# Five pairs of node blocks of a graph layer multiplied by seven half products

### What does this kernel compute?

```python
# x [4096, 512], adj [4096, 4096] and weight [512, 512], bias [512]: all float32
support = jnp.matmul(x, weight)
output = jnp.matmul(adj, support)
x = layernorm(x + output + bias, axis=-1)      # eps 1e-5, no scale, no shift
```

### What does the change do?

Five of the twelve pairs (pieces 9, 11, 13, 15 and 17) are multiplied by a scheme of Strassen's kind. A pair is a product of a 2x2 array of quarters (two node blocks by two halves of the features) with another (two node blocks by two halves of the rows); plainly it takes eight half products, here seven, over eight sums and differences of quarters. Two of the eight are made by GpSimd, six by VectorE in three instructions; the sums are then split into high and low parts like the data. Four of the seven products are collected apart, over all five pairs, in the accumulator `acc`; they are joined once in `joined`, and each feature block of the aggregate is the sum of its accumulator and of `joined`, made by VectorE before it is split. Only the last pair is now taken feature block by feature block. The ring of split parts is 44 half blocks long (32 before), and the weight and the residual rows are loaded and split one piece later. The host lays out the five pairs in the order of the scheme.

```diff
+SEVEN = "SWSWSWSWSWSS"
+COLUMNS = {"O": 4, "s": 4, "S": 8, "W": 14}
-WEIGHT_AFTER = 12
-RESIDUAL_AFTER = 15
+PART_QUARTERS = 44
+BLOCK_QUARTERS = 4
+SUMS = 8
+LAST_PIECE = len(PIECES) - 1
+LAST_MAIN = LAST_PIECE - 1
+WEIGHT_AFTER = 13
+RESIDUAL_AFTER = 16
...
+SEVEN_ORDER = [(0, X, 1), (0, X, 0), (0, ADJ, 0), (1, X, 0), (1, ADJ, 0), (1, X, 1), (1, ADJ, 1), (0, ADJ, 1)]
...
+            def edges(i):
+
+                w = SEVENTHS.index(i)
+                s = sums[:, w % 2]
+                if w > 1:
+                    pool.wait_ge(sums_lo_ready, w - 1)
+                pool.wait_ge(landed[i], DMA)
+                nc.gpsimd.tensor_tensor(s[:, 2:3], raw_quarters(i, 0, 1), raw_quarters(i, 5, 6),
+                                        ALU.add).then_inc(edges_ready, 1)
+                nc.gpsimd.tensor_tensor(s[:, 3:4], raw_quarters(i, 6, 7), raw_quarters(i, 7, 8),
+                                        ALU.subtract).then_inc(edges_ready, 1)
...
+                    if HOMES[i][1] is not None:
+
+                        act.wait_ge(pieces_multiplied, HOMES[i][1] + 1)
+                    if kind == "W":
+                        nc.scalar.activation(quarters(hi, i, 0, 6), raw_quarters(i, 1, 7), ACT.Copy).then_inc(hi_ready, 1)
+                    else:
+                        nc.scalar.activation(quarters(hi, i, 0, COLUMNS[kind]), raw_piece(i), ACT.Copy).then_inc(hi_ready, 1)
+                if KINDS[i - 1] == "W":
+
+                    w = SEVENTHS.index(i - 1)
+                    act.wait_ge(differences_ready, w + 1)
+                    act.wait_ge(edges_ready, 2 * w + 2)
+                    act.wait_ge(corners_ready, w + 1)
+                    act.wait_ge(crossed_ready, w + 1)
+                    nc.scalar.activation(quarters(hi, i - 1, 6, 14), sums[:, w % 2], ACT.Copy).then_inc(sums_hi_ready, 1)
...
+            act.wait_ge(w_lo_ready, 1)
+            act.wait_ge(part_products_complete, 1)
+            nc.scalar.activation(joined[:, 0:2, 0:HALF], part_products[:, 0], ACT.Copy).then_inc(first_product_copied, 1)
+
             for f in range(FBLOCKS):
-                act.wait_ge(agg_complete, f + 1)
-                nc.scalar.activation(agg_hi[:, f], agg[:, f], ACT.Copy).then_inc(agg_hi_ready, 1)
+                act.wait_ge(joined_added, f + 1)
+                nc.scalar.activation(agg_hi[:, f], joined[:, f], ACT.Copy).then_inc(agg_hi_ready, 1)
...
+                elif kind == "W":
+
+                    w = SEVENTHS.index(i)
+                    s = sums[:, w % 2]
+                    if w > 1:
+                        dve.wait_ge(sums_lo_ready, w - 1)
+                    dve.wait_ge(landed[i], DMA)
+                    nc.vector.tensor_tensor(s[:, 0:2], raw_quarters(i, 0, 3, 2), raw_quarters(i, 1, 8, 6),
+                                            ALU.subtract).then_inc(differences_ready, 1)
+                    dve.wait_ge(differences_ready, w + 1)
+                    nc.vector.tensor_tensor(s[:, 4:6], raw_quarters(i, 5, 7), s[:, 0:2], ALU.add).then_inc(corners_ready, 1)
+                    dve.wait_ge(hi_ready, i - OPENING + 1)
+                    low(quarters(lo, i, 0, 6), raw_quarters(i, 1, 7), quarters(hi, i, 0, 6)).then_inc(lo_ready, 1)
+                    dve.wait_ge(corners_ready, w + 1)
+                    nc.vector.tensor_tensor(s[:, 6:8], raw_quarters(i, 3, 5), s[:, 4:6],
+                                            ALU.subtract).then_inc(crossed_ready, 1)
                 else:
                     dve.wait_ge(hi_ready, i - OPENING + 1)
-                    nc.vector.tensor_tensor(lo[:, part], raw[:, source], hi[:, part].bitcast(FP32),
-                                            ALU.subtract).then_inc(lo_ready, 1)
+                    low(quarters(lo, i, 0, COLUMNS[kind]), raw_piece(i),
+                        quarters(hi, i, 0, COLUMNS[kind])).then_inc(lo_ready, 1)
+                if KINDS[i - 1] == "W":
+                    w = SEVENTHS.index(i - 1)
+                    dve.wait_ge(sums_hi_ready, w + 1)
+                    low(quarters(lo, i - 1, 6, 14), sums[:, w % 2], quarters(hi, i - 1, 6, 14)).then_inc(sums_lo_ready, 1)
...
+            upper, lower = joined[:, 0:2], joined[:, 2:4]
+            left_half, right_half = slice(0, HALF), slice(HALF, FEATURES)
+            dve.wait_ge(part_products_complete, 1)
+            dve.wait_ge(first_product_copied, 1)
+            nc.vector.tensor_tensor(lower[:, :, right_half], upper[:, :, left_half], part_products[:, 2],
+                                    ALU.add).then_inc(base_ready, 1)
+            dve.wait_ge(base_ready, 1)
+            nc.vector.tensor_tensor(upper[:, :, right_half], lower[:, :, right_half], part_products[:, 1],
+                                    ALU.subtract).then_inc(upper_right_ready, 1)
+            nc.vector.tensor_tensor(lower[:, :, left_half], lower[:, :, right_half], part_products[:, 3],
+                                    ALU.subtract).then_inc(lower_left_ready, 1)
+            dve.wait_ge(upper_right_ready, 1)
+            dve.wait_ge(lower_left_ready, 1)
+            nc.vector.tensor_tensor(lower[:, :, right_half], lower[:, :, left_half], part_products[:, 1],
+                                    ALU.subtract).then_inc(lower_right_ready, 1)
+
+            dve.wait_ge(lower_right_ready, 1)
             for f in range(FBLOCKS):
+                dve.wait_ge(agg_complete, f + 1)
+                nc.vector.tensor_tensor(joined[:, f], agg[:, f], joined[:, f], ALU.add).then_inc(joined_added, 1)
                 dve.wait_ge(agg_hi_ready, f + 1)
-                nc.vector.tensor_tensor(agg_lo[:, f], agg[:, f], agg_hi[:, f].bitcast(FP32),
-                                        ALU.subtract).then_inc(agg_lo_ready, 1)
+                low(agg_lo[:, f], joined[:, f], agg_hi[:, f]).then_inc(agg_lo_ready, 1)
...
+            def part_product(target, i, x, adj, opens, closes):
+
+                for f in range(2):
+                    last = products(target[:, f], cut(hi, i, x, f), cut(lo, i, x, f), part(hi, i, adj, adj + 1),
+                                    part(lo, i, adj, adj + 1), opens and f == 0, closes and f == 1)
...
+                if kind == "W":
+                    w = SEVENTHS.index(i)
+                    opens, closes = w == 0, i == LAST_SEVEN
+                    part_product(part_products[:, 0], i, 0, 1, opens, closes)
+                    part_product(agg_quarters[:, 0:2, 0], i, 2, 3, False, False)
+                    pe.wait_ge(sums_lo_ready, w + 1)
+                    part_product(part_products[:, 3], i, 6, 9, opens, closes)
+                    part_product(part_products[:, 1], i, 8, 7, opens, closes)
+                    last = part_product(part_products[:, 2], i, 10, 11, opens, closes)
+                    if closes:
+                        last.then_inc(part_products_complete, 1)
+                    part_product(agg_quarters[:, 0:2, 1], i, 12, 5, False, False)
+                    last = part_product(agg_quarters[:, 2:4, 0], i, 4, 13, False, False)
...
-                for i, piece in enumerate(PIECES[MAIN_PIECES:], MAIN_PIECES):
-                    if f == 0:
-                        pe.wait_ge(lo_ready, i - OPENING + 1)
-                    last = aggregate(f, piece)
-                last.then_inc(agg_complete, 1)
+                aggregate(f, LAST_PIECE).then_inc(agg_complete, 1)
...
+                        pe.wait_ge(agg_hi_ready, f + 1)
+                    nc.tensor.matmul(target, agg_hi[:, f, cuts[t]], w_hi[:, f, columns], start=f == 0 and j != right,
+                                     stop=False)
+                    nc.tensor.matmul(target, agg_hi[:, f, cuts[t]], w_lo[:, f, columns], start=False, stop=False)
+                    if j == 0:
                         pe.wait_ge(agg_lo_ready, f + 1)
-                    last = products(target, agg_hi[:, f, cuts[t]], agg_lo[:, f, cuts[t]], w_hi[:, f, columns],
-                                    w_lo[:, f, columns], f == 0 and j != right, f == FBLOCKS - 1)
+                    last = nc.tensor.matmul(target, agg_lo[:, f, cuts[t]], w_hi[:, f, columns], start=False,
+                                            stop=f == FBLOCKS - 1)
```

More of the change, by code:

```diff
@@ L50, with homes @@
 PAIR = FEATURES + ROWS
-assert END_PIECES * KB <= PART_BLOCKS and SINGLES <= PART_BLOCKS and FBLOCKS == TILES
+SEVEN_ORDER = [(0, X, 1), (0, X, 0), (0, ADJ, 0), (1, X, 0), (1, ADJ, 0), (1, X, 1), (1, ADJ, 1), (0, ADJ, 1)]
+SEVENTHS = [i for i, kind in enumerate(KINDS) if kind == "W"]
+LAST_SEVEN = SEVENTHS[-1]
+assert len(KINDS) == len(PIECES) and FBLOCKS == TILES == 2 * KB and FEATURES == ROWS
+assert KINDS[LAST_PIECE] == KINDS[LAST_MAIN] == "S"
+def homes():
+    taken, found, first = [], [], 0
+    for kind in KINDS:
+        if first + COLUMNS[kind] > PART_QUARTERS:
+            first = 0
+        behind = first + COLUMNS[kind]
+        older = [i for i, (a, z) in enumerate(taken) if a < behind and first < z]
+        taken.append((first, behind))
```

(120 more changed lines are left out.)

42 lines of the change are left out of this document (17 added, 25 removed).

### What did one profiled run look like?

One profiled execution on the slowest core, in us unless ns is written; L12 is line 12 of the kernel. 1 busy time (PEld: TensorE's weight loads), 2 busy tenths in 40 slices (PEclk: granted clock), 3 DMA queues, 4 the chain that ended last, 5 costly groups with the idle time before them and its releaser, 6 DMA issues.

```text
span 110.9 us, 1304 instructions; the slowest of 8 cores (110.0 to 110.9 us)
## 1 busy us (share of the span) xinstructions
PE 103.7 (94%) x466; PEld 85.4 (77%) x466; DVE 53.2 (48%) x68; ACT 39.5 (36%) x37; POOL 5.4 (5%) x8
## 2 busy tenths in 40 slices
PE   6997999999999999999999999999999999999900
PEld 4775888888888888888888888888888888888900
DVE  0417948447560887056688080707000222267970
ACT  5222177165606570246870606060000222213350
POOL 0000000000000003950000000000000000000000
PEclk9999999999999999999999999999999999999997
DMA  2989999999999999999999700000000000000225
GB/s 48 191 276 345 315 312 307 343 378 324 335 346 289 144 322 359 322 340 366 343 325 340 260 15 0 0 6 0 0 0 0 0 0 0 0 0 6 95 95 189
DMA packets 5382, 20.33 MB, mean 183 GB/s; under 512 B 512, under 2 KB 640, under 8 KB 3840
## 3 DMA queue, kind: packets, MB, share of 16 engines
q1 hardware_dynamic: 5376, 20.25, 56.8%
HBM read 19.20 MB, written 1.05 MB: 183 GB/s over the span
## 4 chain that ended last, share of the span: by engine, by line
PE 86%; DMA 6%; DVE 2%; issue 1%; SPq 1%; DVEq 0%
PE agg L377 23%; PE agg L378 23%; PE agg L379 23%; DMA raw<-operands 6%; PE acc L377 3%; PE acc L379 3%; PE acc L378 3%; PE agg L398 3%; PE agg L401 2%; PE agg L404 2%; SPq L177 1%; DVE normal L368 0%; DVE hi L264 0%; DVE std L326 0%; SPq L178 0%
## 5 line engine op out<-in xcount | busy, mean ns | idle before, releaser
L273 DVE TENSOR_TENSOR lo<-raw,hi 128x2048 fp32r<-128x2048 f32 (+1 forms) x16 | 32.5, 2029 | 28.1 <-ACT hi L224 28.0
L377 PE MATMUL agg<-hi 128*128 128x512 f32 x112 | 43.6, 389 | 0.0
L378 PE MATMUL agg<-lo,hi 128*128 128x512 f32 x112 | 43.6, 389 | 0.0
L379 PE MATMUL agg<-hi,lo 128*128 128x512 f32 x112 | 43.6, 389 | 0.0
L224 ACT ACTIVATE hi<-raw 128x2048 fp32r<-128x2048 f32 (+1 forms) x16 | 27.3, 1704 | 33.3 <-DMA raw<-operands 22.1
L379 PEld LDWEIGHTS agg<-hi,lo 128*128 128x128 f32 x112 | 21.0, 188 | 4.4
L377 PEld LDWEIGHTS agg<-hi 128*128 128x128 f32 x112 | 21.0, 188 | 4.4
L378 PEld LDWEIGHTS agg<-lo,hi 128*128 128x128 f32 x112 | 21.0, 188 | 4.3
L285 DVE TENSOR_TENSOR agg_lo<-agg,agg_hi 128x512 fp32r<-128x512 f32 x4 | 2.8, 692 | 16.1 <-ACT agg_hi L239 16.1
L239 ACT ACTIVATE agg_hi<-agg 128x512 fp32r<-128x512 f32 x4 | 2.4, 599 | 18.0 <-PE agg L379 18.0
L206 POOL TENSOR_TENSOR residual<-residual,bias_all 128x512 f32<-128x512 f32 x4 | 5.2, 1324 | 42.8 <-DMA residual<-x_rows 42.8
(11 more groups left out here) (42 smaller groups left out, 51.8 us busy)
## 6 DMA issues: line engine op xcount, KB each, us to landing
raw<-operands SPq DMA_DIRECT2D x12, 1024.0 KB, 19.7
raw<-operands SPq DMA_DIRECT2D x8, 256.0 KB, 6.7
raw<-operands SPq DMA_DIRECT2D x4, 512.0 KB, 10.2
w_raw<-weight SPq DMA_DIRECT2D x1, 1024.0 KB, 20.1
residual<-x_rows SPq DMA_DIRECT2D x1, 1024.0 KB, 24.5
out<-normal SPq DMA_DIRECT2D x4, 256.0 KB, 2.1
bias_all<-bias SPq DMA_DIRECT2D x1, 256.0 KB, 22.6
eye_raw<-identity SPq DMA_DIRECT2D x1, 64.0 KB, 22.2
```

The costliest lines, as they stand in the source:

```text
L273: nc.vector.tensor_tensor(lo[:, part], raw[:, source], hi[:, part].bitcast(FP32), ALU.subtract).then_inc(lo_ready, 1)
L377: nc.tensor.matmul(target, left_hi, right_hi, start=start, stop=False)
L378: nc.tensor.matmul(target, left_hi, right_lo, start=False, stop=False)
L379: return nc.tensor.matmul(target, left_lo, right_hi, start=False, stop=stop)
```

### How long did it take before?

| | |
|---|---|
| Time, median of 3 runs | 114.46 us (112.9 to 114.47) |
| Profiled execution: its own time, and its span | 112.44 us, 110.9 us |
| TensorE busy | 103.7 us, 94% of the span, 466 instructions |
| TensorE's share of the chain that ended last | 86% |
| VectorE busy | 53.2 us, 48% |
| ScalarE busy | 39.5 us, 36% |
| GpSimd busy | 5.4 us, 5% |
| Idle of TensorE put down to another engine's data | 0.7 us, once, in the opening |

### Faster or slower?

New time over old: 1.0625, so slower.

The changed kernel takes 120.75 us (median of 4 runs, 120.57 to 121.67); the kernel before, run beside it on the same chip, 113.95 us. The ratio is 1.0625, 95% interval 1.0522 to 1.0729: slower, where no change was forecast. Some executions of any of these kernels fall into a slower state, in which one die shows a lower granted clock; medians are over all executions, ratios over the others alone.

A forecast was written before the change was run, and what follows sets the result against it. TensorE, 94% busy, was taken to bound the kernel. Matmul time saved -2.4, the end +2.6 and the third pair +0.2 summed to +0.4 us, giving 114.8 us, within 2%; range 113.0 to 116.4 us.

The forecast's parts named there:

- The matmul time saved: TensorE, five pairs: seven half products take 4.96 us against 5.44 for a plain pair, saving 2.4 us on the path.
- The end: Finished feature blocks pass VectorE, ScalarE and VectorE again, strictly one after the other, delaying TensorE's first output tile: 2.6 us lost.
- The middle: Third of the five pairs tight, 0.2 us allowed; other pairs have room, and GpSimd's work is off the path.
- the reckoning: Third pair: piece 14 lands at 49.8; VectorE's passes end at 56.5, just when TensorE asks for the sums.
- The lower clock: Gaps before the last product and late piece 13 sums slow some matmuls: about 118 us; over 2% slower, chance 0.14.

### Why was the prediction wrong?

**The matmul time saved: right, a little large.** It said that five pairs in seven half products would save 2.4 us. The one pair that ran undisturbed took 5.03 us instead of 5.44, so five save about 2.05.

**The end: right.** It said that the finished feature blocks, now passed one strictly after the other through VectorE, ScalarE and VectorE again, would cost 2.6 us. From the first to the last product with the weight the time rose from 11.12 to 13.61 us, 2.5. When VectorE made the next block's sum before the low part of the last, there was no wait there and the time fell from 1.0625 to 1.037 of that of the kernel before.

**The middle: wrong, and this is the step that failed.** It allowed 0.2 us for a wait in the third of the five pairs, held that the other pairs had room and that GpSimd's work lay off the path. On the slowest core TensorE lost 6.1 us in the first four pairs, waiting for the sums, and 1.4 more to a lower clock behind the longest gap. The prediction took VectorE's durations from passes that had run alone; it did not ask what GpSimd would be doing beside them. It put this cost at nothing.

**The main cause is that GpSimd's residual adds, which before the change ran while VectorE was nearly idle, now run across VectorE's chain for the fourth pair and stretch it.** Before, they ran from 43.5 to 48.7 us, and VectorE was busy for 1.28 us between 43 and 49, as the timeline before shows (start, duration, engine, line, operation, idle before):

```profile
41.47 2.28 DVE L277 TENSOR_TENSOR w_lo<-w_raw,w_hi 128x2048 fp32r<-128x2048 f32 x1
...
43.53 5.15 POOL L206 TENSOR_TENSOR residual<-residual,bias_all 128x512 f32<-128x512 f32 x4 [42.83 <-DMA residual<-x_rows]
...
48.48 2.35 DVE L273 TENSOR_TENSOR lo<-raw,hi 128x2048 fp32r<-128x2048 f32 x1 [4.72 <-ACT hi L224]
```

In the change they queue behind the sums of the fourth pair (piece 15), which lands at 56.2 us, and run from 60.3 to 68.3, when VectorE has no free moment. The six passes of that pair took 13.65 us, against 8.37 for the same six of the fifth pair, with GpSimd idle. With those adds alone moved to VectorE, behind its last pass, the wait in the fourth pair vanished on all eight cores and the ratio fell from 1.0625 to 1.0263, some 4.1 us of 113 (the two intervals allow 1.5 to 6.7). The trace had put 2.8 us of gap and 1.4 of slow matmuls on that pair; that the two figures agree so closely is partly luck, since which core is slowest changes. With the two sums taken from GpSimd instead, the residual adds started earlier, beside the third pair's passes, all eight cores waited 2.6 to 4.6 us there, and the ratio stayed at 1.0644. With GpSimd left nothing at all to do, the ratio was 1.0448: every pass of VectorE was back to 2.29 us, but VectorE had the two sums to make as well, so what GpSimd's two sums cost by themselves is not shown.

How the two engines meet is read from the durations. A pass of VectorE is longer by about 0.53 us beside one of GpSimd's adds of 256 columns, and by about 1.09 beside one of 512, whatever its own length (0.68 became 1.78 us, 2.28 became 3.38); and an add of GpSimd that takes 0.74 us alone takes 2.78 beside VectorE's passes of 2.29. The Trainium skill, "SBUF — State Buffer", section "Who interferes with whom", says that a VectorE instruction with two inputs in SBUF contends with a GpSimd instruction that reads SBUF, and calls the ports that the two share an exclusive lock. The trace agrees in kind: each engine lengthens by a step that goes with the size of the other's instruction, though the steps are some 0.2 us shorter than that instruction takes alone (0.53 of 0.74, 1.09 of 1.29, 2.04 of 2.29).

**The third pair's wait has a second cause: place in line.** VectorE turns to the sums of the third pair (piece 13) only after its pass over the next piece, 14, and bias, residual rows and identity, 1.3 MB, were loaded ahead of that piece. The prediction took its arrival, 49.8 us, from one core of the kernel before, and reckoned that the sums would then be split at 56.5, just in time. On the eight cores of that kernel the conversion of piece 14 starts anywhere from 47.3 to 52.3 us, and the metric is the slowest core. In the change it started at 52.7 on the slowest core, and the sums were split at 59.8. With GpSimd idle the four cores that had piece 14 by 49.8 us did not wait in the third pair, and the four that had it at 51.0 us or later waited 1.2 to 2.75 us: the reckoning held for cores as early as the one that it was read from, and not for the late ones. With the adds moved and the end interleaved, putting those loads behind the last pair brought the conversion from 48.8 to 51.6 us down to 44.6 to 47.2, the wait shrank from as much as 2.2 us to 0.2 on one core and none on the others, and the ratio went from 1.0115 to 0.9932.

So with the residual adds, the end and the loads placed otherwise, the kernel with seven half products is 0.7% faster than the kernel before (0.3 to 1.1). Whether these placements would do anything for the kernel before was not run. Splitting the sums before the next pair did not help: with the adds moved and the end interleaved it gave 1.018, and VectorE idled 2.1 us in each pair for ScalarE.

**The lower clock: named, but for the wrong pair.** The prediction named a lower clock, behind late sums of the third pair and behind the gaps at the end, as the strongest way to a loss of over 2%, at about 118 us, and gave such a loss a chance of 0.14. In the middle and the end of the profiled execution each core has one such stretch: behind the third pair's wait on three cores, behind the fourth pair's on three, the slowest among them, and at the end on two. On the slowest core the waits themselves cost more than it did: 6.1 against 1.4 us. The busy time by windows of that core:

```profile
70.40:73.30 2.90, 0.25 (x4) 0.08 (x2) 2.90 (x3) 2.39 (x2) 2.90 (x2) 0.93 0.00 0
73.30:75.00 1.70, 1.70 (x8) 1.70 (x9) 1.59 (x3) 0.00 (x0) 0.43 (x1) 0.50 0.00 0
```

The columns are the stretch, its length, busy time (and instructions) of TensorE, its weight loads, VectorE, ScalarE and GpSimd, then the granted clock, the share of the transfer engines and GB/s. TensorE was nearly idle for 2.9 us, and its clock behind that was 0.50, the 1.2 GHz level, at which matmuls of 256 columns came 0.21 us apart instead of 0.12; from 77 us on it was 1.00 again. The Trainium skill, "TensorE: Matmul & The Clock Gate", section "Part 1: The HAM clock gate", names the same two levels and says that activity releases the upper one; the trace agrees.

### What carries over to other kernels?

When work is added to an engine, look at what runs on its neighbour in the same microseconds, and not only at its share of busy time: an operation that was harmless in an idle stretch became the largest loss once it ran beside busy passes. Take durations for a sum from rows in which the neighbours were as busy as they will be. If a small matmul saving needs a chain of vector passes, check the landing time and the place in line of every input of that chain too, and on every core: the slowest one sets the time.

### What did the runs show of the hardware beside this?

The loss is mutual and not small: the four residual adds on GpSimd took 5.15 us beside a nearly idle VectorE, 7.92 in the change, and 12.22 when, with the two sums made by VectorE, they ran beside the passes of the third pair.

A gap in TensorE's work did not always lower its clock. In the change two cores waited almost equally long in the fourth pair: behind 2.17 us the clock stayed at 1.00, behind 2.18 us it was 0.50 for the next 3 us. After a gap of 3.02 us, start to start, in the third pair (all sums and residual adds on VectorE) the matmuls went on 0.12 us apart, while after 2.92 us on the change's slowest core they went on at 0.21. So a wait costs its own length, and sometimes half as much again (1.4 us behind a gap of 2.8), which its length alone did not decide here.
